# A graph network on one core: masks scattered into three tables, counts into two

### Which function is being tuned?

```python
# layer 0
mask = full((N, N), -inf)
mask = mask.at[src, dst].set(w[edge_type - 1])       # the last of equal edges wins
mask[i, i] = w[3] where the diagonal is still -inf
q, k, v = x @ wq.T + bq, x @ wk.T + bk, x @ wv.T + bv
q2, k2, v2 = second projections of each, in 16 heads of 64
attn = softmax(q2 @ k2.T / 8 + mask)
x = layernorm(x + (attn @ v2) @ wo.T + bo)
# layer 1
src, dst = src and dst with the N self loops behind them
h = x * rsqrt(mean(x * x) + eps) * rms_w @ W_down
xl, xr = h @ Wl, h @ Wr                              # 4 heads of 64
e = einsum(leaky_relu(xl[src] + xr[dst]), att)
p = exp(e - segment_max(e, dst)[dst])
alpha = p / segment_sum(p, dst)[dst]
o = segment_sum(alpha * xl[src], dst)
out = layernorm(x + o @ W_up)
```

### Which lines change?

The mask goes into three tables of 17 tiles each, started six steps apart, instead of two of 30 and 21 tiles, ten steps apart. The fold of each table into the mask takes two operations in place of three for the one. The count goes into two tables by turns, each filled with 0.5 on the diagonal instead of 1.0 in one; GpSimd adds the two after loading them. The second count tile shares space with the bias row and the attention row, so the count is loaded after the bias additions, and the load of the attention row waits for the finished count; loads queued behind that load wait with it.

```diff
-MASK_TILES = 30
-MASK_LAG = 10
+MASK_TABS = 3
+MASK_TILES = ET // MASK_TABS
+MASK_LAG = 6
...
+        count_more = at("count_more", 138 * K - 4 * NT * N, [P, NT, N], F32)
...
-        mask_more = at("mask_more", 102 * K, [P, NT, N], F32)
+        mask_more = [at(f"mask_more{i}", 102 * K + i * 4 * NT * N, [P, NT, N], F32) for i in range(1, MASK_TABS)]
...
                     eng.dma_start(src_row[:], srcL.partition_broadcast(P)).then_inc(rows_loaded, 16)
                     eng.dma_start(dst_row[:], dstL.partition_broadcast(P)).then_inc(rows_loaded, 16)
-                    eng.wait_ge(xb_ready, 1)
+                    eng.wait_ge(count_ready, 1)
                     eng.dma_start(att_row[:], att.partition_broadcast(P)).then_inc(att_loaded, 16)
...
-            eng.wait_ge(tab_filled, 32)
-
-            for step in range(MASK_LAG + ET - MASK_TILES):
-                for i, t in enumerate((step, MASK_TILES + step - MASK_LAG)):
-                    first, end = (0, MASK_TILES) if i == 0 else (MASK_TILES, ET)
-                    if not first <= t < end:
+            eng.wait_ge(tab_filled, 16 * MASK_TABS)
+
+            for step in range(MASK_TILES + MASK_LAG * (MASK_TABS - 1)):
+                for i in range(MASK_TABS):
+                    k = step - MASK_LAG * i
+                    if not 0 <= k < MASK_TILES:
                         continue
+                    t = MASK_TILES * i + k
                     eng.wait_ge(idx_ready, t // GT + 1)
-                    if t > first:
-                        eng.wait_ge(mask_put[i], 16 * (t - first))
+                    if k:
+                        eng.wait_ge(mask_put[i], 16 * k)
                     eng.indirect_dma_start(tab_mask[i], bass.IndirectOffsetOnAxis(ap=idx0[:, t:t + 1].bitcast(U32), axis=0),
                                            wedge[:, t:t + 1], None).then_inc(mask_put[i], 16)
...
-            eng.wait_ge(count_filled, 32)
+            eng.wait_ge(count_filled, 64)
             eng.wait_ge(same_ready, EG)
             for t in range(ET):
-                if t >= 1:
-                    eng.wait_ge(count_put, 16 * t)
-                eng.indirect_dma_start(tab_count, bass.IndirectOffsetOnAxis(ap=idx1[:, t:t + 1].bitcast(U32), axis=0),
-                                       same[:, t:t + 1], None, compute_op=ALU.add).then_inc(count_put, 16)
-            eng.wait_ge(count_put, 16 * ET)
-            eng.dma_start(count[:], tab_count[0:NN, :].rearrange("(r p m) o -> p r (m o)", p=P, m=N)) \
-               .then_inc(count_loaded, 16)
+                if t >= 2:
+                    eng.wait_ge(count_put[t % 2], 16 * (t // 2))
+                eng.indirect_dma_start(tab_count[t % 2], bass.IndirectOffsetOnAxis(ap=idx1[:, t:t + 1].bitcast(U32), axis=0),
+                                       same[:, t:t + 1], None, compute_op=ALU.add).then_inc(count_put[t % 2], 16)
+            eng.wait_ge(xb_ready, 1)
+            for i, dst in enumerate((count, count_more)):
+                eng.wait_ge(count_put[i], 16 * ((ET + 1 - i) // 2))
+                eng.dma_start(dst[:], tab_count[i][0:NN, :].rearrange("(r p m) o -> p r (m o)", p=P, m=N)) \
+                   .then_inc(count_loaded, 16)
+            eng.wait_ge(count_loaded, 32)
+            eng.tensor_tensor(count[:], count[:], count_more[:], ALU.add).then_inc(count_ready, 1)
             eng.wait_ge(score_filled, 32)
...
-                    eng.wait_ge(mask_loaded, 32)
-                    link(eng.scalar_tensor_tensor(out=mask[:, r, :], in0=mask_more[:, r, :], scalar=FAR, in1=mask[:, r, :],
-                                                  op0=ALU.is_equal, op1=ALU.mult))
-                    link(eng.scalar_tensor_tensor(out=mask_more[:, r, :], in0=mask_more[:, r, :], scalar=FAR,
-                                                  in1=mask_more[:, r, :], op0=ALU.not_equal, op1=ALU.mult))
-                    link(eng.tensor_tensor(mask[:, r, :], mask[:, r, :], mask_more[:, r, :], ALU.add))
+                    eng.wait_ge(mask_loaded, 16 * MASK_TABS)
+                    for more in mask_more:
+                        link(eng.scalar_tensor_tensor(out=mask[:, r, :], in0=more[:, r, :], scalar=FAR, in1=mask[:, r, :],
+                                                      op0=ALU.is_equal, op1=ALU.mult))
+                        link(eng.scalar_tensor_tensor(out=mask[:, r, :], in0=more[:, r, :], scalar=0.0, in1=mask[:, r, :],
+                                                      op0=ALU.max, op1=ALU.add))
```

More of the change, by code:

```diff
@@ L84, in gnn @@
         bank = [psum[:, i, :] for i in range(8)]
-        tab_mask = [nc.dram_tensor(f"tab_mask{i}", [NN + P, 1], F32, kind="Internal").ap() for i in range(2)]
-        tab_count = nc.dram_tensor("tab_count", [NN + P, 1], F32, kind="Internal").ap()
+        tab_mask = [nc.dram_tensor(f"tab_mask{i}", [NN + P, 1], F32, kind="Internal").ap() for i in range(MASK_TABS)]
+        tab_count = [nc.dram_tensor(f"tab_count{i}", [NN + P, 1], F32, kind="Internal").ap() for i in range(2)]
         tab_score = [nc.dram_tensor(f"tab_score{i}", [NN + P, H1], F32, kind="Internal").ap() for i in range(2)]
@@ L235, in gnn @@
         score_filled = sem("score_filled")
-        mask_put = [sem(f"mask_put{i}") for i in range(2)]
-        count_put = sem("count_put")
+        mask_put = [sem(f"mask_put{i}") for i in range(MASK_TABS)]
+        count_put = [sem(f"count_put{i}") for i in range(2)]
         mask_loaded = sem("mask_loaded")
         count_loaded = sem("count_loaded")
+        count_ready = sem("count_ready")
         xb_ready = sem("xb_ready")
@@ L366, in _ @@
                     eng.wait_ge(consts, 3)
-                    eng.dma_start(tab_count[0:NN, :].rearrange("(r p m) o -> p r (m o)", p=P, m=N), diag[:]) \
-                       .then_inc(count_filled, 16)
-                    eng.dma_start(tab_count[NN:NN + P, :], diag[:, 0, 0:1]).then_inc(count_filled, 16)
+                    for tab in tab_count:
+                        eng.dma_start(tab[0:NN, :].rearrange("(r p m) o -> p r (m o)", p=P, m=N), diag[:]) \
+                           .then_inc(count_filled, 16)
+                        eng.dma_start(tab[NN:NN + P, :], diag[:, 0, 0:1]).then_inc(count_filled, 16)
                 if V2_ + 4 <= g < V2_ + 6:
@@ L422, in _ @@
                               base=0, pattern=[[-1, P]], channel_multiplier=1).then_inc(consts, 1)
-            eng.affine_select(out=diag[:], in_=diag[:], compare_op=ALU.not_equal, fill=1.0,
+            eng.affine_select(out=diag[:], in_=diag[:], compare_op=ALU.not_equal, fill=0.5,
                               base=0, pattern=[[P, NT], [-1, N]], channel_multiplier=1).then_inc(consts, 1)
@@ L428, in _ @@
             eng.wait_ge(consts, 3)
-            eng.dma_start(tab_mask[1][0:NN, :].rearrange("(p m) o -> p (m o)", p=P), far[:, 0:NN // P]) \
-               .then_inc(tab_filled, 16)
+            for i in range(1, MASK_TABS):
+                eng.dma_start(tab_mask[i][0:NN, :].rearrange("(p m) o -> p (m o)", p=P), far[:, 0:NN // P]) \
+                   .then_inc(tab_filled, 16)
             eng.memset(far[:, NN // P:], FAR).then_inc(far_ready, 1)
@@ L439, in _ @@
                .then_inc(tab_filled, 16)
-            eng.wait_ge(tab_filled, 32)
-            for step in range(MASK_LAG + ET - MASK_TILES):
-                for i, t in enumerate((step, MASK_TILES + step - MASK_LAG)):
-                    first, end = (0, MASK_TILES) if i == 0 else (MASK_TILES, ET)
-                    if not first <= t < end:
+            eng.wait_ge(tab_filled, 16 * MASK_TABS)
[3 more added lines that the diff above has]
+                    if not 0 <= k < MASK_TILES:
                         continue
+                    t = MASK_TILES * i + k
                     eng.wait_ge(idx_ready, t // GT + 1)
-                    if t > first:
-                        eng.wait_ge(mask_put[i], 16 * (t - first))
+                    if k:
+                        eng.wait_ge(mask_put[i], 16 * k)
                     eng.indirect_dma_start(tab_mask[i], bass.IndirectOffsetOnAxis(ap=idx0[:, t:t + 1].bitcast(U32), axis=0),
                                            wedge[:, t:t + 1], None).then_inc(mask_put[i], 16)
-            eng.wait_ge(mask_put[0], 16 * MASK_TILES)
-            eng.wait_ge(mask_put[1], 16 * (ET - MASK_TILES))
+            for i in range(MASK_TABS):
+                eng.wait_ge(mask_put[i], 16 * MASK_TILES)
             eng.wait_ge(v2_lo_ready, 6)
-            for i, dst in enumerate((mask, mask_more)):
+            for i, dst in enumerate([mask] + mask_more):
                 eng.dma_start(dst[:], tab_mask[i][0:NN, :].rearrange("(r p m) o -> p r (m o)", p=P, m=N)) \
@@ L1005, in sums1 @@
                     eng.reciprocal(m1[:, r, 3, two], m1[:, r, 2, two]).then_inc(sum1_ready, 1)
-            eng.wait_ge(count_loaded, 16)
+            eng.wait_ge(count_ready, 1)
             maxima1(0)
```

### What does the profiler show before the change?

How to read it: one execution, slowest core, us unless ns; L and a number is a source line. 1 busy time by engine, 2 the same in 40 slices (tenths; PEclk the granted TensorE clock), 3 DMA queues, 4 the chain that set the end, 5 groups by cost and what they waited for, 6 DMA issues and landing times.

```text
span 538.3 us, 7501 instructions
## 1 busy us (share of the span) xinstructions
PE 438.6 (81%) x2604; PEld 411.6 (76%) x2604; DVE 358.9 (67%) x770; ACT 256.9 (48%) x568; POOL 220.4 (41%) x183
## 2 busy tenths in 40 slices
PE   4999999999999949999999999779999960000294
PEld 3999888999999948999998888769999950000283
DVE  4897677875444286888888856775787771018757
ACT  4555443553334315766666641445666650004952
POOL 6121123554444474344434331354657777720000
PEclk9999999999999969999999999998999995555598
DMA  8699833245344333222222249711020000045002
GB/s 283 234 197 348 367 119 119 80 142 171 119 134 140 127 97 80 60 40 40 40 41 39 40 87 397 260 0 1 0 45 2 1 1 1 2 143 209 1 2 117
DMA packets 25071, 58.22 MB, mean 108 GB/s; under 512 B 12624, under 2 KB 13264, under 8 KB 24528
## 3 DMA queue, kind: packets, MB, share of 16 engines
q1 hardware_dynamic: 13616, 54.70, 30.1%
q0 software_dynamic: 11424, 3.12, 6.1%
HBM read 49.58 MB, written 8.22 MB: 107 GB/s over the span
## 4 chain that ended last, share of the span: by engine, by line
DMA 37%; POOL 12%; issue 8%; DVE 4%; PE 3%; ACT 2%; SPq 0%; DVEq 0%; POOLq 0%
DMA tab_count<-same,idx 35%; POOL tab_score L483 10%; ACT p L657 1%; POOL xn L462 1%; PE psum L1296 1%; DMA sc<-tab_score 1%; DVE m L990 1%; DVE sc L988 1%; DVE stats L892 1%; DVE xn L891 1%; PE psum L1054 1%; DMA tab_score<-score_e,self_idx 1%; PE psum L1056 0%; PE psum L1055 0%; ACT p L664 0%
## 5 line engine op out<-in xcount | busy, mean ns | idle before, releaser
L470 POOL DMA_INDIRECT tab_count<-same,idx x51 | 88.1, 1727 | 114.1 <-DMA tab_count<-same,idx 114.0
L450 POOL DMA_INDIRECT tab_mask<-wedge,idx x51 | 55.6, 1090 | 105.9 <-DMA tab_mask<-wedge,idx 91.3
L710 DVE TENSOR_TENSOR w_lo<-w_raw,w_hi 128x1024 fp32r<-128x1024 f32 x55 | 67.8, 1234 | 21.2 <-ACT w_hi L495 20.9
L1266 PE MATMUL psum<-lr_hi,onehot 128*128 128x260 f32 x306 | 73.6, 284 | 0.0
L1267 PE MATMUL psum<-lr_lo,onehot 128*128 128x260 f32 x306 | 73.5, 282 | 0.0
L1054 PE MATMUL psum<-xT_hi,w_hi 128*128 128x384 f32 x192 | 67.0, 349 | 7.8 <-DVE w_lo L751 6.6
L1055 PE MATMUL psum<-xT_lo,w_hi 128*128 128x384 f32 x192 | 65.8, 343 | 0.0
L1056 PE MATMUL psum<-xT_hi,w_lo 128*128 128x384 f32 x192 | 65.8, 343 | 0.0
L1296 PE MATMUL psum<-ident,p 128*128 128x128 f32 x36 | 7.1, 382 | 69.2 <-ACT p L664 69.2
L495 ACT ACTIVATE w_hi<-w_raw 128x1024 fp32r<-128x1024 f32 x55 | 57.7, 1051 | 9.9 <-DMA w_raw<-in_w_stream 6.2
L483 POOL DMA_INDIRECT tab_score<-score_e,idx x51 | 53.8, 1055 | 18.7 <-issue 18.7
(11 more groups left out here) (201 smaller groups left out, 1076.3 us busy)
## 6 DMA issues: line engine op xcount, KB each, us to landing
w_raw<-in_w_stream SPq DMA_DIRECT2D x60, 512.0 KB, 3.5
tab_score<-far SPq DMA_DIRECT2D x2, 2304.0 KB, 14.8
src_row<-in_srcL SPq DMA_DIRECT2D x1, 3264.0 KB, 12.5
dst_row<-in_dstL SPq DMA_DIRECT2D x1, 3264.0 KB, 19.8
sc<-tab_score SPq DMA_DIRECT2D x4, 768.0 KB, 9.5
xT_raw<-in_xT SPq DMA_DIRECT2D x4, 384.0 KB, 5.1
xn<-in_x SPq DMA_DIRECT2D x1, 1536.0 KB, 15.6
sc<-tab_score SPq DMA_DIRECT2D x4, 384.0 KB, 4.6
```

The costliest lines, as they stand in the source:

```text
L450: eng.indirect_dma_start(tab_mask[i], bass.IndirectOffsetOnAxis(ap=idx0[:, t:t + 1].bitcast(U32), axis=0), wedge[:, t:t + 1], None).then_i ...
L470: eng.indirect_dma_start(tab_count, bass.IndirectOffsetOnAxis(ap=idx1[:, t:t + 1].bitcast(U32), axis=0), same[:, t:t + 1], None, compute_o ...
L710: eng.tensor_tensor(w_slot(w_lo, wo_lo, down_lo, g), w_raw[:, g % RAW, :], w_slot(w_hi, wo_hi, down_hi, g).bitcast(F32), ALU.subtract).the ...
L1266: eng.matmul(b, hot, lr_hi[:, r, s, :], start=(n == 0), stop=False)
```

### How long did it take before?

| | |
|---|---|
| median of 3 runs | 538.26 us (534.89 to 540.76) |
| profiled execution, span | 538.3 us |
| TensorE busy | 438.6 us (81%) |
| VectorE busy | 358.9 us (67%) |
| ScalarE busy | 256.9 us (48%) |
| GpSimd busy | 220.4 us (41%) |
| count writes in the chain that ended last | 35% of the span |
| score writes of GpSimd in it | 10% of the span |

### What was expected?

Two GpSimd chains of indirect writes, each waiting for the one before, were taken to bound the kernel where the change acts. 538.3 - 30 (score writes) - 6 (mask) = 502 us, 8 times in 10 between 494 and 513 us.

### Faster or slower?

Run time went down by 4.5%.

| | before | after |
|---|---|---|
| median, same session of 4 runs each | 536.58 us (529.79 to 540.76) | 507.19 us (505.88 to 507.72) |
| ratio, 95% interval | | 0.9545 (0.9475 to 0.9616) |
| profiled execution, span | 538.3 us | 505.8 us |
| first and last count write starts | 193.6 and 393.1 us | 186.4 and 291.4 us |
| first and last group of scores ready | 367.8 and 441.3 us | 364.5 and 438.6 us |

The kernel is 4.5% faster; 502 us had been forecast, with a range of 494 to 513 us. The ratio compares fast runs alone; the medians of all runs, which also hold slower ones of the kernel before, differ by 29.4 us or 5.5%.

The account below looks back on a forecast made before the run.

Parts of the forecast that it names:

- The main cause: GpSimd's queue at the end: 54 score writes come only after 51 count writes, though the scores are ready from 367.8 us.
- The pace: Count writes on GpSimd: about 2 us a write with two tables instead of 3.99 us, ending near 290 us.
- The score writes: End of the GpSimd queue: writes follow the scores, the last landing at 447 instead of 477.3 us, 30 us saved.
- From the last score to the last landing: End of the score writes: the last would land about 5.5 us after the last score.
- The mask: Mask chain, ending at 184.8 us: three tables save 5 to 6 us, which move the scores forward too.
- the wait of TensorE: At the mask's end: TensorE idles 6.9 us after VectorE's 7.5 us wait for the loaded mask.
- Counting the steps: Mask writes: three tables take 29 steps instead of 31, 4 us each at the end; load 7 or 8 us sooner.
- The folds: VectorE at the mask's end: three more fold operations add under 2 us; the first fold's 3.26 us beside GpSimd's additions stays.
- The way to a slower kernel: Count writes hinder each other, pace stays 3.99 us, messages start some 40 us late: about 555 us; slower 0.04.
- The sum: Whole kernel: 538.3 - 30 - 6 = 502 us; faster by over 1% 0.93.
- the rest of the program after the last landing: After the last score write lands: 61 us, forecast to stay.

### Why was the prediction right, and where a term was off?

**The main cause, right.** Before, the 54 score writes could not start until a row of 51 count writes had ended, in which each waited for the one before to land. With two tables by turns the next write is issued while the last one lands, and the last count write starts at 291.4 us instead of 393.1 us, 73 us ahead of the first score. With the count alone changed the kernel took 506.25 us, ratio 0.9494 (0.9390 to 0.9598), the gain of the whole change (0.9545). With both tables kept but one write at a time the pace fell back from 2.10 to 3.97 us a write and the kernel took 561.2 us (one run). So it is the overlap, not the second table as such.

**The pace, right.** About 2 us a write and an end near 290 us had been estimated from the 1.56 us that the instruction lasts; 2.10 us and 291.4 us were measured. The trace rows show why such an instruction must not be read as the write: it is over after 1.56 us, while lone writes started a median of 3.4 us apart. The Trainium skill, page "Perfetto Trace Analysis", section "DMA Instruction — SWDGE (GPSIMD)", says that the profiler ends such an instruction when its descriptors are generated, not when the data has moved; this case agrees.

**The score writes, right.** 30 us had been forecast from letting them follow the scores. Before, the last write landed 36.0 us after the last score, now 7.1 us: 28.9 us. From the last score to the last landing 5.5 us had been forecast; of the 1.6 us more, most is the last write of the group before, which started at 438.7 us, just as the last scores came, and took 2.0 us instead of 1.0.

**The mask, mis-sized.** The term that was off is the 5 to 6 us put down to the third mask table (load 7 or 8 us sooner, the wait of TensorE, 6.9 us before, shorter for it, scores forward by as much). With the third mask table alone, where the count row still sets the end, the ratio to the kernel before was 1.0003 (0.9952 to 1.0053), and the change without it, two count tables alone, gained no less (ratio 0.9494 against 0.9545, with overlapping intervals). Between the traces of before and after, the last score moved by 2.7 us, and even these cannot be put down to the third table: the last score started at 433.5, 436.4, 440.7 and 441.3 us in four executions with two mask tables, and at 438.6, 438.8 and 439.4 us in three with three (a fourth was held up by its late count). What the rows show in its place:

- The load did start 8.1 us sooner in that pair of traces (176.7 against 184.8 us), but two mask tables beside two count tables also reached 176.4 us. Counting the steps, in each of which every open table gets one write (31 steps with two tables, 29 with three), did not give the end. Steps near it do last about 4 us (3.9 to 4.4 us), as had been reckoned, but all 31 together took 155.7 us in the kernel before (29.1 to 184.8 us) and 147.5 us beside two count tables (28.9 to 176.4 us), no more than the 29 steps of the kernel after (147.3 us).
- An early load was not an early fold. In the kernel after, the first fold started at 187.7 us, 2.9 us sooner than before, because VectorE sat in a 7.73 us split beside GpSimd's additions of the bias row. With these additions cut to one column the split took 1.23 us, and the fold started at 187.7 us all the same: the last of three mask tiles landed only then, 10.8 us after the first load was issued (in the kernel after it had landed at 186.4 us). The time stayed at 507.15 us.
- The folds grew from nine operations to twelve, 1.8 us more, as had been reckoned. But VectorE's next split came late by it, and TensorE had a second stall of 1.68 us, right before the heads, beside one of 1.68 us that ends at 188.0 us. With two mask tables loaded as early (176.4 us) and two count tables it had no stall before the heads, and the last score came 5.1 us sooner than in the kernel after. The late fold seems to matter too: with three tables loaded at 172.6 us and the first fold at 185.3 us there was no such stall either. These are single traces, so the sizes are rough.
- The stretch at the lower clock was not saved but moved behind the first head. Before, the granted clock fell to 0.50 (1.2 GHz) at about 193 us, while TensorE stood idle for 6.9 us, and was back at 1.00 (2.4 GHz) at about 203 us, after 6 us of matmuls; after the change it was 0.50 from about 201 to 207.6 us, behind the stall before the heads, with TensorE busy all the time. So the first head's attention scores came 5.8 us sooner (200.8 against 206.6 us), those of the second head only 2.7 us (210.9 against 213.6 us), and it stayed 2.7 to 3.3 us up to the scores of layer 1.

The granted clock in the kernel after, by stretches: from and to in us, length, busy us of PE, PEld (TensorE's weight loads), DVE, ACT and POOL (instructions), PEclk, DMA share, GB/s.

```profile
198.00:200.00 2.00, 0.32 (x3) 0.03 (x1) 1.88 (x3) 0.66 (x1) 1.21 (x2) 1.00 0.61 56
200.00:202.00 2.00, 2.00 (x8) 2.00 (x9) 0.91 (x3) 0.59 (x2) 1.70 (x2) 0.70 0.66 133
202.00:204.00 2.00, 2.00 (x7) 1.56 (x7) 0.83 (x5) 1.53 (x6) 1.24 (x1) 0.50 0.66 129
204.00:206.00 2.00, 2.00 (x8) 2.00 (x7) 1.33 (x4) 0.00 (x0) 1.56 (x1) 0.50 0.08 0
206.00:208.00 2.00, 2.00 (x11) 1.90 (x10) 0.00 (x0) 0.29 (x1) 1.69 (x2) 0.60 0.20 0
208.00:210.00 2.00, 2.00 (x13) 1.63 (x11) 1.35 (x2) 2.00 (x4) 1.70 (x2) 1.00 0.23 0
```

TensorE is busy all through 202 to 206 us, at half the full clock: 7 and 8 matmuls in 2 us against 13 once the clock is back.

**The way to a slower kernel, real but under-priced.** The attention row and the last weights now wait for the finished count. That costs nothing while the count ends early: in the kernel after, the added-up counts were ready by 306 us, and the attention row's load was issued at 320.5 us, right behind the load before it. If the pace had stayed at 3.99 us, messages some 40 us late and 555 us had been named. With two tables and one write in flight the first score came 53.4 us later than in the kernel after, and the kernel took 561.2 us.

**The sum.** 28.9 us (score writes, 30 forecast) + 2.7 us (earlier scores, 6 forecast) + 0.9 us (the rest of the program after the last landing, nothing forecast) = 32.5 us, the difference of the spans 538.3 and 505.8 us; 36 us had been forecast. The forecast and this sum start from a traced execution of the kernel before that was longer than its median run; between the medians (536.58 and 507.19 us) the gain is 29.4 us.

### What carries over to other kernels?

Look in a queue of dependent indirect writes at the distance between their starts, not at the length of the instruction: 3.4 us against 1.56 us here means that a second target table, with one write in flight, can nearly halve the row. Ask where the row ends against what comes behind it: this one, with its load and addition, had only to end by about 320 us, when the load that waits for it has its turn, so that the 306 us reached leave slack; GpSimd waits 60.1 us for the first scores anyway. Before giving a third table to a row whose end another engine awaits, follow that engine's own work up to its next use (here a split held up by GpSimd, the landing of all the tiles, and the longer fold), since an earlier end of the row may be lost in these. Take more than one trace of such a row before a few us are put down to a change: the same kernel loaded its mask at 184.8, 184.4 and 180.8 us.

### What was not expected of the hardware?

- GpSimd's additions on SBUF tiles held a VectorE operation for almost their whole length and hardly lost anything themselves: a split that reads two SBUF tiles took 7.73 us beside three additions of 7.16 us in all, and 1.23 us without them, while the additions took 7.06 us in the kernel before, where VectorE ran beside only part of them. The Trainium skill, page "GPSIMD Engine Reference", section "8. Key points", says that GpSimd shares its SBUF interfaces with VectorE and contends with VectorE instructions that have two SBUF inputs; this agrees, and the trace adds how much.
- Single count writes were far slower than the median: in the kernel before, the two that met the loads of the edge rows (3264 KB each, issued at 321.6 and 322.0 us) were followed by their successors only 14.5 and 8.3 us later, against a median of 3.45 us. All five traces with one count write in flight have such a distance, of 14.5 to 15.0 us. The row that ends at 291 us is over before these loads begin; its longest distance is 3.08 us.

GpSimd in the kernel before, timeline: the second and third line each wait for the write above them.

```profile
323.08 1.73 POOL L470 DMA_INDIRECT tab_count<-same,idx  x1 [2.14 <-DMA tab_count<-same,idx]
337.60 2.07 POOL L470 DMA_INDIRECT tab_count<-same,idx  x1 [12.79 <-DMA tab_count<-same,idx]
345.93 1.55 POOL L470 DMA_INDIRECT tab_count<-same,idx  x1 [6.26 <-DMA tab_count<-same,idx]
```
